# A different order of the opening: v first in four banks, x normalised on ScalarE

**Profiler page.** The page is one execution under the profiler, slowest core; times in us unless marked ns, Lnnn a source line. Parts: engine busy times, 40 slices in busy tenths (PEclk is TensorE's granted clock), DMA queues, the critical chain, the costliest instruction groups (busy, mean ns, idle before and its releaser), DMA issues.

```text
span 381.3 us, 6234 instructions; the slowest of 8 cores (376.8 to 381.3 us)
## 1 busy us (share of the span) xinstructions
PE 370.5 (97%) x1974; PEld 316.6 (83%) x1974; DVE 278.6 (73%) x688; ACT 235.1 (62%) x563; POOL 155.0 (41%) x217
## 2 busy tenths in 40 slices
PE   6899999999999999999999999999999999999996
PEld 4577888998899897888889988888888888888885
DVE  4587868876987787547377779797877987589514
ACT  4444458887888867645568888987656343733410
POOL 1341324364446543422206543955555556160000
PEclk9899999999999999999999999999999999999999
DMA  7954544446545664343314556495167111002003
GB/s 176 329 134 112 132 87 109 98 113 168 164 108 148 174 157 123 83 110 84 83 31 110 164 140 161 96 247 162 28 176 231 37 29 28 2 0 83 29 0 111
DMA packets 29424, 43.40 MB, mean 114 GB/s; under 512 B 4176, under 2 KB 10576, under 8 KB 29392
## 3 DMA queue, kind: packets, MB, share of 16 engines
q1 hardware_dynamic: 29392, 43.01, 42.2%
HBM read 20.98 MB, written 5.24 MB: 69 GB/s over the span
## 4 chain that ended last, share of the span: by engine, by line
PE 77%; DVE 9%; DMA 5%; ACT 4%; issue 2%; SPq 1%; POOL 1%; DVEq 0%; POOLq 0%; ACTq 0%
PE job L585 16%; PE job L674 10%; PE score L682 9%; PE job L599 8%; PE out L682 8%; PE tr L631 7%; PE out L654 7%; PE score L617 4%; PE score L620 4%; DMA first_stage<-wv 2%; PE out L599 2%; DVE probs L970 2%; DVE pT L983 2%; DMA ring<-wq 2%; ACT probs L815 2%
## 5 line engine op out<-in xcount | busy, mean ns | idle before, releaser
L1184 POOL TENSOR_SCALAR probs<-probs,inv_sums 128x256 f32<-128x256 f32 (+1 forms) x128 | 67.8, 543 | 122.8 <-DVE inv_sums L977 122.8
L815 ACT ACTIVATE probs<-probs,neg_max 128x256 f32<-128x256 f32 (+1 forms) x128 | 70.7, 557 | 14.9 <-DVE neg_max L970 14.7
L970 DVE CUSTOM_DVE_ANT_0 probs<-score,band 128x256 f32<-128x256 f32 (+1 forms) x128 | 57.0, 482 | 2.8 <-PE score L620 2.0
L983 DVE TENSOR_TENSOR pT<-tr,pT 128x512 fp32r<-128x512 f32 (+1 forms) x96 | 53.1, 594 | 6.9 <-ACT pT L827 5.6
L585 PE MATMUL job<-ctxT,wqk 128*128 128x512 f32 x192 | 54.2, 419 | 1.8 <-ACT ctxT L801 1.3
L827 ACT ACTIVATE pT<-tr 128x512 fp32r<-128x512 f32 (+1 forms) x96 | 45.3, 520 | 14.7 <-PE tr L631 14.5
L585 PE MATMUL job<-xT,wqk 128*128 128x512 f32 x180 | 47.2, 399 | 0.0
L631 PE MATMUL tr<-ident,probs 128*128 128x128 f32 x320 | 43.6, 273 | 0.3 <-POOL probs L1184 0.3
L585 PEld LDWEIGHTS job<-ctxT,wqk 128*128 128x128 f32 x192 | 35.0, 196 | 9.4 <-ACT ctxT L801 1.9
L654 PE MATMUL out<-pT,v 128*128 128x256 f32 (+3 forms) x256 | 42.3, 308 | 0.0
L631 PEld LDWEIGHTS tr<-ident,probs 128*128 128x128 f32 x320 | 36.7, 140 | 3.7 <-DVE pT L983 1.0
(11 more groups left out here) (136 smaller groups left out, 624.0 us busy)
## 6 DMA issues: line engine op xcount, KB each, us to landing
k_twice<-k_hi SPq DMA_DIRECT2D x64, 128.0 KB, 3.2
q_stack<-q_parts SPq DMA_DIRECT2D x64, 128.0 KB, 2.3
heads<-out_sb SPq DMA_DIRECT2D x12, 256.0 KB, 4.1
heads_raw<-heads SPq DMA_DIRECT2D x8, 384.0 KB, 5.0
ring<-wk SPq DMA_DIRECT2D x9, 256.0 KB, 4.5
ring<-wq SPq DMA_DIRECT2D x9, 256.0 KB, 3.2
x<-x SPq DMA_DIRECT2D x8, 256.0 KB, 8.6
ring<-wo SPq DMA_DIRECT2D x8, 256.0 KB, 3.5
```

The lines of the kernel that those rows point to most:

```text
L815: act.activation(probs[:, h, score_span(i)], probs[:, h, score_span(i)], ACT.Exp, bias=neg_max[:, c:c + 1], scale=-1.0, accum_out=sums[:, ...
L970: nc.vector.tensor_tensor_reduce(out=probs[:, h, score_span(i)], in0=score_ps[h][:, 0:n], in1=band[:, at_key:at_key + n], scale=-(HEAD ** ...
L983: dve.tensor_tensor(pT[:, h, LO, first:first + n, :], tr_ps[h][:, 0:n * P].rearrange("p (n m) -> p n m", m=P), pT[:, h, HI, first:first + ...
L1184: pool.tensor_scalar(probs[:, h, score_span(i)], probs[:, h, score_span(i)], inv_sums[:, c:c + 1], 1.0, ALU.mult, ALU.mult).then_inc(norme ...
```

**Old kernel.**

| what | value |
|---|---|
| time, median of 3 runs | 381.52 us (381.28 to 381.69) |
| span of the profiled execution, slowest core | 381.3 us |
| spans of the eight cores | 376.8 to 381.3 us |
| TensorE matmul busy | 370.5 us, 97% |
| VectorE busy | 278.6 us, 73% |
| ScalarE busy | 235.1 us, 62% |
| GpSimd busy | 155.0 us, 41% |
| HBM read and written | 20.98 MB and 5.24 MB |

**Computes.**

```python
def _L0_xattn_ref(query, key, value, Wq, Wk, Wv, Wo):
    q = (query @ Wq).reshape(Bq, Sq, NUM_HEADS, HEAD_DIM).transpose(0, 2, 1, 3)
    k = (key @ Wk).reshape(Bq, Sq, NUM_HEADS, HEAD_DIM).transpose(0, 2, 1, 3)
    v = (value @ Wv).reshape(Bq, Sq, NUM_HEADS, HEAD_DIM).transpose(0, 2, 1, 3)
    local_mask = jnp.abs(idx[:, None] - idx[None, :]) > WINDOW
    scores = jnp.einsum('bhqd,bhkd->bhqk', q, k) / jnp.sqrt(jnp.float32(HEAD_DIM))
    scores = jnp.where(local_mask, -jnp.inf, scores)
    attn = jax.nn.softmax(scores, axis=-1)
    out = jnp.einsum('bhqk,bhkd->bhqd', attn, v)
    return out.transpose(0, 2, 1, 3).reshape(Bq, Sq, EMBED) @ Wo

def _reference_tuple_inner(x, W_r, W_k, W_v, mu_r, mu_k):
    x_prev = jnp.concatenate([jnp.zeros((B, 1, C), x.dtype), x[:, :-1, :]], axis=1)
    xr = mu_r * x + (1.0 - mu_r) * x_prev
    xk = mu_k * x + (1.0 - mu_k) * x_prev
    r = jax.nn.sigmoid(jnp.einsum('btc,dc->btd', xr, W_r))
    k_act = jnp.square(jax.nn.relu(jnp.einsum('btc,dc->btd', xk, W_k)))
    return r * jnp.einsum('btc,dc->btd', k_act, W_v)

x = x + jnp.tanh(g_xattn[0]) * _L0_xattn_ref(_layernorm(x), ctx_1024, ctx_1024, Wq, Wk, Wv, Wo)
x = x + jnp.tanh(g_ffn[0]) * _L0_ffn_ref(_layernorm(x), W_r, W_k, W_v, mu_r, mu_k)
```

**Modification.** The opening takes the chunks of ctx and of v's weights in turn. As each pair has been split, its twelve matmuls go into four banks, one for each tile of v. The last chunk of each v tile is a job of its own. The first batch's x is then transposed into the two score banks and the two transpose banks, not the job banks. The rows of x are normalised by ScalarE as x * rstd + (-mean * rstd), from statistics taken for all four tiles at once. Three later chunks are loaded into slots of the first stage rather than the ring, and v's weights lie as [group][chunk][128][512] in DRAM.

```diff
--- before.py
+++ after.py
@@ -97,15 +97,14 @@
 
 
 def startup():
-    out = [split("ctx", 0, 0), split("k", 0)] + [split("ctx", 0, d) for d in range(1, DT)]
-    out += [split("v", 0, d) for d in range(DT)]
-    out += [job("k", 0), ("stats", 0, 0), job("v", 0, 0, 0), ("stats", 0, 1), ("apply", 0, 0), split("q", 0),
-            job("v", 0, 0, 1), ("apply", 0, 1), ("stats", 0, 2), ("stats", 0, 3), split("k", 1),
-            job("x", 0, 0), job("v", 0, 0, 2), ("apply", 0, 2), ("apply", 0, 3), split("ctx", 1, 0), job("x", 0, 1),
-            job("v", 0, 0, 3), job("x", 0, 2), job("x", 0, 3), split("ctx", 1, 1), job("k", 1),
-            split("ctx", 1, 2), job("q", 0), split("ctx", 1, 3), ("stats", 1, 0), split("q", 1), ("stats", 1, 1),
-            job("v", 1, 0, 0), ("apply", 1, 0), ("stats", 1, 2), job("v", 1, 0, 1), ("apply", 1, 1), ("stats", 1, 3),
-            job("q", 1), ("apply", 1, 2)]
+    out = []
+    for d in range(DT):
+        out += [split("ctx", 0, d), split("v", 0, d)] + ([("chunk_of_v", d)] if d < DT - 1 else [])
+    out += [split("k", 0), split("k", 1)] + [("stats", 0, t) for t in range(TILES)] + [("scale", 0)]
+    out += [job("v", 0, 0, t) for t in range(TILES)] + [split("q", 0)] + [("apply", 0, t) for t in range(TILES)] + [job("k", 0)]
+    out += [("turn_first", t) for t in range(TILES)] + [split("ctx", 1, d) for d in range(DT)] + [job("k", 1), split("q", 1), job("q", 0)]
+    out += [("stats", 1, t) for t in range(TILES)] + [job("v", 1, 0, 0), ("scale", 1), ("apply", 1, 0), ("apply", 1, 1),
+            job("v", 1, 0, 1), ("apply", 1, 2), job("q", 1)]
     out += [("scores", 0, 0), job("x", 1, 0), ("apply", 1, 3), job("x", 1, 1), job("v", 1, 0, 2), ("scores", 0, 1),
             job("x", 1, 2), job("x", 1, 3), job("v", 1, 0, 3), ("scores", 0, 2)]
     return out
@@ -158,8 +157,10 @@
 SPLIT_IN = [n for n, part in enumerate(PARTS_OF_PLAN) for u in part if u[0] == "split"] + [LAST + 2] * len(AFTER_STEPS)
 FIRST_STAGE = 10
 RING = 3
-
-BY_VECTOR = [c for n, c in enumerate(CHUNKS[:15]) if n not in (6, 8, 9, 10, 12)]
+AGAIN_IN_FIRST = {FIRST_STAGE + RING + n: TILES + n for n in range(IN_START - FIRST_STAGE - RING)}
+IN_RING = [c for c in range(FIRST_STAGE, len(CHUNKS)) if c not in AGAIN_IN_FIRST]
+
+BY_VECTOR = CHUNKS[:2 * DT] + [("k", 1), ("ctx", 1, 1), ("ctx", 1, 3)]
 VECTOR_IN_START = len(BY_VECTOR)
 BY_VECTOR += [("o", 4), ("o", 6)]
 BY_POOL = [c for c in CHUNKS if c not in BY_VECTOR]
@@ -187,7 +188,11 @@
     after = {}
     ends = [n for n, u in enumerate(PLAN) if u[0] == "job" and u[2] != 0]
     start = PLAN.index(job("k", 2, half=1))
+    last_first = PLAN.index(("turn_first", TILES - 1))
     for i, n in enumerate(ends):
+        if PLAN[n] == job("k", 0):
+            after.setdefault(last_first, []).append(PLAN[n][1])
+            continue
         urgent = {"q": "turn", "k": "scores"}.get(PLAN[n][1][0])
         nearest = next((m for m in range(n, len(PLAN)) if PLAN[m][0] == urgent), None)
         before_next = nearest is not None and (i + 1 == len(ends) or nearest < ends[i + 1])
...
@@ -378,7 +388,7 @@
             if kind == "ctx":
                 return ctx_t[chunk[1], i]
             if kind == "v":
-                return wv[i][:, chunk[1] * 512:(chunk[1] + 1) * 512]
+                return wv[chunk[1], i]
             return {"q": wq, "k": wk, "o": wo, "mk": mix_w["k"], "mr": mix_w["r"], "mv": mix_w["v"]}[kind][i]
 
         def job_bank(what):
@@ -396,6 +406,11 @@
             dst = [q_parts[:, a, :] for a in (HI, LO)] if what[0] == "q" else [k_hi[:, :], None]
             return dst, job_bank(what)[:, :]
 
+        def first_parts(t):
+
+            bank = (score_ps + tr_ps)[t]
+            return [xT[0][:, a, :, t * P:(t + 1) * P] for a in (HI, LO)], bank[:, :].rearrange("p (d n) -> p d n", d=DT)
+
         def of_head(h):
             return slice(h * HEAD, (h + 1) * HEAD)
 
...
@@ -477,21 +494,19 @@
                              heads_of(s).rearrange("p (t n) -> p t n", n=P)).then_inc(stored[SPILLED.index(s) % 2], 16)
 
 
-            for c in range(9):
+            for c in range(FIRST_STAGE):
                 load_chunk(c)
             load_x(0)
-            for c in range(9, FIRST_STAGE + RING):
+            for c in range(FIRST_STAGE, IN_START):
                 load_chunk(c)
+            double_k(0)
             load_x(1)
-            double_k(0)
             for n in "kr":
                 sp.dma_start(mu[n][:, :], mu_of[n]).then_inc(small_loaded, 16)
             for i, g in enumerate((g_attn, g_mix)):
                 sp.dma_start(tanh_g[:, i:i + 1], g.rearrange("(a n) -> a n", a=1).to_broadcast([P, 1])).then_inc(small_loaded, 16)
-            for c in range(FIRST_STAGE + RING, IN_START):
-                load_chunk(c)
+            double_k(1)
             stack_q(0)
-            double_k(1)
             stack_q(1)
             loads = {}
             for c in range(IN_START, len(CHUNKS)):
@@ -561,37 +576,50 @@
                     last = pe.transpose(job_bank(what)[:, d * P:(d + 1) * P], xn_tile(b, t)[:, d * P:(d + 1) * P], ident[:, :])
                 last.then_inc(job_full, 1)
 
+            def turn_first(t):
+                pe.wait_ge(x_normed, t + 1)
+                for d in range(DT):
+                    last = pe.transpose((score_ps + tr_ps)[t][:, d * P:(d + 1) * P], xn_tile(0, t)[:, d * P:(d + 1) * P], ident[:, :])
+                last.then_inc(first_turned, 1)
+
             def project_qk(what, half):
 
                 name, s = what
                 pair, b = STEPS[s]
                 bank = job_bank(what)
                 src = xT[b] if name == "q" else ctxT[b]
-                first = name == "k" and s == 0
                 if half != 1:
                     bank_free(what)
-                    if not first:
-                        pe.wait_ge(*split_done(weights_for(name, s)))
-                    if name == "q":
+                    pe.wait_ge(*split_done(weights_for(name, s)))
+                    if name == "q" and b == 0:
+                        pe.wait_ge(first_done, TILES)
+                    elif name == "q":
                         pe.wait_ge(job_done, job_value(("x", b, TILES - 1)))
                 order = [(d, a, c) for d in range(DT) for a, c in PRODUCTS]
                 count = len(order)
                 for n in {None: range(count), 0: range(count // 2), 1: range(count // 2, count)}[half]:
                     d, a, c = order[n]
-                    if first and (a, c) == (HI, HI):
-                        pe.wait_ge(split_hi, max(CHUNKS.index(chunk) for chunk in (("ctx", b, d), weights_for(name, s))) + 1)
-                    elif first:
-                        pe.wait_ge(*split_done(("ctx", b, d) if c == LO else weights_for(name, s)))
                     last = pe.matmul(bank[:, :], wqk[:, pair % 2, "qk".index(name), a, d, :], src[:, c, d, :],
                                      start=n == 0, stop=n == count - 1)
                 if half != 0:
                     last.then_inc(job_full, 1)
 
+            def chunk_of_v(d):
+
+                for a, c in ((HI, HI), (LO, HI), (HI, LO)):
+                    if (a, c) == (HI, HI):
+                        pe.wait_ge(split_hi, max(CHUNKS.index(chunk) for chunk in (("ctx", 0, d), ("v", 0, d))) + 1)
+                    else:
+                        pe.wait_ge(*split_done(("ctx", 0, d) if a == LO else ("v", 0, d)))
+                    for t in range(TILES):
+                        pe.matmul(job_bank(("v", 0, 0, t))[:, :], ctxT[0][:, a, d, t * P:(t + 1) * P], wv_p[:, c, d, :],
+                                  start=d == 0 and (a, c) == (HI, HI), stop=False)
+
             def project_v(what):
 
                 _, b, g, t = what
                 bank_free(what)
-                for d in range(DT):
+                for d in [DT - 1] if (b, g) == (0, 0) else range(DT):
                     if t == 0:
                         pe.wait_ge(*split_done(("v", g, d)))
                         pe.wait_ge(*split_done(("ctx", b, d)))
...
@@ -805,7 +837,22 @@
                 act.wait_ge(job_full, job_value(what))
                 if what[0] in "qk" and what[1] > 0:
                     act.wait_ge(q_stacked if what[0] == "q" else k_doubled, 64 * what[1])
+                if what == ("k", 1):
+                    act.wait_ge(job_done, job_value(("k", 0)))
                 act.activation(dst[HI], bank, ACT.Copy).then_inc(job_hi, 1)
+
+            def first_hi_part(t):
+                dst, bank = first_parts(t)
+                act.wait_ge(first_turned, t + 1)
+                act.activation(dst[HI], bank, ACT.Copy).then_inc(first_hi, 1)
+
+            def ln_apply(b, t):
+                if (b, t) == (1, 3):
+                    act.wait_ge(job_full, job_value(("x", 1, 0)))
+                act.wait_ge(x_loaded[b][t], 16)
+                act.wait_ge(rstd_ready, b + 1)
+                act.activation(xn_tile(b, t), x_tile(b, t), ACT.Identity, bias=minus_mean[:, t:t + 1],
```

(78 more changed lines are left out.)

**Estimate beforehand.** TensorE was taken to bound the kernel. A second k job 5.8 us earlier, less 0.6 us for new waits on ScalarE, gave a gain of 5.2 us: 376.3 us, range 374.3 to 379.6 us.

**Effect.** The kernel needs nearly the same time, 0.28% less.

The changed kernel takes 380.71 us (median), the kernel before beside it 381.66 us: a ratio of 0.9972 (95% interval 0.9959 to 0.9986). It is faster by 0.28%, 1.1 us, about a fifth of the 5.2 us that were forecast. One of the nine executions of each kernel was slower (404.64 and 406.57 us, in the changed kernel at a granted clock of 0.885 on its slowest core); such executions count in the medians, and are left out of the ratios.

The account below looks back on a forecast made before the run.

Parts of the forecast that it names:

- What bounds the kernel: Whole kernel: TensorE bounds it, busy in 276.77 of 280 us from 100 us on, so savings in the opening reach the end.
- The first jobs: Opening: v's matmuls start as chunk pairs arrive, so the second k job starts at 23.3 us, 5.8 us earlier.
- VectorE in the way of the first k job: Opening: VectorE does four statistics of 0.61 us and variances before v's low parts; first k job starts at about 19 us.
- The failed step: ScalarE takes over the normalising, with x's and ctx's splits in one row: 0.6 us off the gain for new waits.
- The layout of v's weights: Loads of v's weights: placing each chunk in one piece brings a few tenths at most.
- The way to the other side: Opening: half clock in new gaps, ScalarE's longer row delays x's parts and second ctx; 382.5 us, chance of slower 0.08.

**Why the prediction was wrong.**

The forecast was a gain of 5.2 us, 376.3 us, in a range of 374.3 to 379.6 us. Measured were 380.71 us against 381.66 us. The direction was right. The gain was the difference of two terms, 5.8 us for an earlier second k job less 0.6 us for new waits, and both were mis-sized. Taking the latest core at each point, they were 3.7 us and 2.8 us, which leaves 0.9 us; in the mean of the cores they were 4.25 us and 2.3 us.

- **What bounds the kernel: right.** The forecast held that TensorE bounds the kernel, so that a gain in the opening reaches the end. TensorE is busy in 274.84 of the 280 us from 100 us on, and from the first transposes of probabilities to its last matmul both kernels take 320.8 to 321.2 us on seven of eight cores.
- **The first jobs: right on the path, too large in the gain.** The forecast put the second k job at 23.3 us. It came at 23.88 us in the mean of the cores, but at 25.51 us on the latest. And the gain of 5.8 us was counted from 29.11 us, a figure of the slowest core, while the mean core was at 28.13 us. Mean to mean the gain is 4.25 us, latest to latest 3.7 us (29.20 to 25.51 us).
- **VectorE in the way of the first k job: right on the wait, without its price.** The forecast said that VectorE would do the statistics of x ahead of v's low parts and so hold the first k job back to about 19 us. It started at 18.4 to 20.6 us, after 0.3 to 2.6 us of waiting for v's low parts. What wasn't counted is that on one core, after 2.51 us of waiting, the job's twelve matmuls took 4.61 us where they take 3.06 us on the slowest core: that is the core at 25.51 us. With the second batch's x and the small loads issued early, it was such a core that set the time (4.62 us for the twelve matmuls, after 2.58 us of waiting).
- **The failed step: 0.6 us taken off for new waits on ScalarE.** The new waits and delays behind the second k job took 2.3 us in the mean: 0.25 us up to the first scores, and 2.05 us from there to the first transposes of probabilities (12.38 us before, 14.43 us after). On the slowest core of the profile that stretch grew by 3.6 us (12.39 to 15.97 us). This is the main cause of the small gain: it gave back over half of what the opening had gained. About 2 us of the time come from a wait that the forecast didn't have. ScalarE waited 6.5 us for the small loads of the gates, which the change had moved behind the second batch's x; only then came v's high part, the variances, the normalised x and its transposes, before which TensorE stood for 1.24 us. With nothing but ScalarE's tanh of the gates taken later, the kernel took 378.91 us where the kernel before took 381.58 us (a ratio of 0.9916, interval 0.9891 to 0.9941, against 0.9972 for the change), so a single waiting instruction had cost most or all of those 2 us; in that kernel's profile the scores also came 0.2 us sooner behind the second k job in the mean, which the edit doesn't explain. Loading the small tensors early, or the second x, or both, gave the same within the intervals (0.9921 to 0.9932).
- **The copies of q: not in the forecast.** Before the first scores TensorE stood for another 1.55 us on the slowest core, until the last of four copies of q landed. It took 4.0 us from issue to landing where such a copy took 2.2 to 2.3 us before, as the second batch's x and a doubling of k were now issued just ahead of it. With that x loaded early, the copies landed in 2.3 to 2.4 us and no core waited over 0.2 us.
- **The rest of that stretch.** With all these waits gone it still takes 13.53 us against 12.38 us before. 0.4 us of the difference are v's high part standing behind ScalarE's normalising, as an edit of the order showed; 0.7 us stay, and I can name only part of them, 0.23 us of waiting for the low part of the transposed x. The cause of the rest stays open. With the loads issued early and the order mended, the kernel took 378.49 us beside 382.46 us (a ratio of 0.9883, interval 0.9854 to 0.9912), a gain of 4.5 us, so most of the forecast gain was there to be had.
- **The layout of v's weights: too small.** "A few tenths at most" was wrong for the kernel before: storing v's weights in pieces, and nothing else, made it faster by 0.39% (0.16 to 0.63%), 1.5 us. The changed kernel with the old layout brought nothing (1.0000, interval 0.9977 to 1.0022), against 0.9967 (0.9951 to 0.9984) with the new one beside it; that difference of 1.1 us isn't clear of the noise. The new order makes v's first chunk the second load of all, and in the old layout it was split at 6.9 to 8.1 us on three of eight cores, where with the new one it was split at 4.2 to 4.9 us on all.
- **The way to the other side** was named rightly in kind: new gaps, the half clock behind them, and ScalarE's longer row, which had to give back 6 us and gave back 2.3 us in the mean. But the wait for the small loads stood in the diff itself, in SyncE's list, and the forecast didn't follow that list.

The clock's part shows on the slowest core. From 38 to 41 us, a stretch that holds most of the two waits, TensorE was busy for 0.98 of 3 us at a granted clock of 1.00. In the next four us the granted clock was 0.72, 0.50, 0.50 and 0.58, and then 1.00 again. The v job there took 4.09 us where others take 2.88 us, because a part of its matmuls ran at half speed, and the 0.83 of the stretch from 40 to 50 us is the mean of both. The Trainium skill ("TensorE: Matmul & The Clock Gate", section "What's actually happening") has two clock levels, 1.2 and 2.4 GHz. The rows agree: the lowest is half of the highest.

**What to carry to other kernels.**

When a list of work is reordered, follow each queue to its end, the one that issues loads as well. A tiny load that one engine waits for in order can hold a whole opening: here four loads of 2 KB or less in a late place cost about 2 us of the time, twice what the whole change gained. And where the slowest of eight cores sets the time, compare mean with mean and latest with latest: one forecast for all cores set against a row of the slowest core overstated the gain up to the second k job by 1.6 us in the mean and by 2.1 us on the latest core.

**What the runs showed of the hardware.**

A load of 0.5 KB, issued behind 1 MB of x, took 3.0 to 7.25 us from issue to landing on the eight cores. With the x issued 13 us earlier it took 2.5 to 4.1 us. A copy of 128 KB took 2.2 to 2.4 us where the x had landed long before, and 3.1 to 4.0 us on the slowest core of the changed kernel, close behind the x and four other copies of 128 KB.

Waits of TensorE of the same length were followed by half speed on some cores and not on others. In the changed kernel, 2.51 us of waiting before the first k job were followed by twelve matmuls in 4.61 us on one core, and 2.59 us by twelve in 3.02 us on another.

Cutting 256 KB chunks of v out of rows of 4 KB instead of storing each in one piece cost the kernel before 0.39% of its time (0.16 to 0.63%), though each of a chunk's 128 runs is 2 KB long in both layouts. Why isn't shown.
